# A decoder layer: every second head's P in tiles 4 to 7 transposed by DMA, one x1 buffer, context tiles every six pairs

### What is the reference?

```python
x = x + attn(layernorm(x))           # 16 heads of 64, 2 key/value heads, causal:
#   attn = softmax(q k^T / 8, masked);  o = attn @ v;  o @ wo^T
x = x + xattn(layernorm(x), ctx, mask)  # y = fp8(x) @ fp8(ctx) + mask, one scale per tensor: 448 / max|.|
x = x + ffn(layernorm(x))            # router softmax over 16 experts, each expert takes its top 256 tokens
```

### What was edited?

In wide tiles the second head of each pair (a "far" head) is no longer transposed on TensorE. ScalarE and VectorE write its P as two f16 halves into a new buffer `far`, and two DMA transposes on SyncE's queue put them into slot 1 of `pT`. Its product with v follows two units later, behind that of the next near head, and the two pairs in flight have their own halves of the PSUM bank of o. The 4 KB for `far` come from the second x1 buffer: x1 of the tile before is loaded at pair 1, and its statistics are taken in pairs 6 and 7 and at pair 0 of the next tile. All magnitudes of the context beyond the first two loads are spread over tiles 0 to 7 (`mags_at`) rather than 24 of them in the opening projection. The rounding of context tiles starts at tile 8, one every six pairs.

```diff
-        x1 = at("x1", [P, 2, D], F32, R1 + 52 * KB)
+        x1 = at("x1", [P, D], F32, R1 + 56 * KB)
+        far = at("far", [P, 2, L], F16, R1 + 52 * KB)
...
-        MAGS = 24
+        context_at = {QT * PAIRS + 6 * n: n for n in range(NT)}
...
+        def is_far(g):
+
+            t, u = unit_of(g)
+            return t % QT >= NARROW and u % 2 == 1
...
+        def values_in(g):
+
+
+            t, u = unit_of(g)
+            if g == 0:
+                return []
+            if t % QT < NARROW:
+                return [g - 1]
+            if u % 2 == 0:
+                return [g - 1] if t % QT == NARROW and u == 0 else []
+            return [g - 1, g - 2] if u > 1 or t % QT > NARROW else [g - 1]
...
+        mags_at = [(1, 2, 3, 5, 6, 7), (1, 2, 3, 5, 6, 7), (2, 3, 5, 6), (2, 3, 5, 6),
+                   (2, 3, 5, 6), (2, 3, 5, 6), (1, 2, 3, 5, 6), (1, 2, 3, 4, 5, 6, 7)]
...
             def load_x1(t):
-                if t >= 2:
-
-                    sp.wait_ge(x1_stored[t % 2], t // 2 * 16)
-                    sp.wait_ge(x1_max, t - 1)
-                sp.dma_start(x1[:, t % 2, :], x_rows[t * P:(t + 1) * P, :]).then_inc(x1_loaded[t % 2], 16)
+                if t:
+
+                    sp.wait_ge(x1_max, t)
+                    sp.wait_ge(x1_stored[(t - 1) % 2], ((t - 1) // 2 + 1) * 16)
+                sp.dma_start(x1[:], x_rows[t * P:(t + 1) * P, :]).then_inc(x1_loaded[t % 2], 16)
...
+            def transpose_far(g):
+
+                width = (unit_of(g)[0] % QT + 1) * P
+                sp.wait_ge(far_lo, far_n[g] + 1)
+                sp.wait_ge(pv_done, pv_n[g - 2])
+                for hl in range(2):
+                    sp.dma_start(pT[:, 1, hl, 0:width // P, :], far[:, hl, 0:width], transpose=True).then_inc(far_loaded, 16)
...
+                for p in range(PAIRS):
+                    pair = t * PAIRS + p
+                    if i >= NARROW:
+                        transpose_far(first_unit(t) + 2 * p + 1)
...
+                    if p == 1 and t:
+                        if t > 1:
+                            load_x1(t - 1)
+                        transpose_o(t - 1, 1)
+                    if context_of(pair, 5) is not None:
+                        n = context_of(pair, 5)
+                        store_cq(n)
+                        if n + 1 < NT:
+                            load_ctx(n + 1)
+                    if p == 5:
+                        if b < B - 1:
+                            transpose_x(t)
+                            if t + 1 < (B - 1) * QT:
+                                load_xa(t + 1)
+                        transpose_o(t, 0)
+                    if p == 6 and t:
+                        store_x1(t - 1)
+                    if (t, p) in mag_n and mag_n[t, p] + 2 < NT + DT:
+                        load_mag(mag_n[t, p] + 2)
...
-                prob_transposes(g)
+                if not is_far(g):
+                    prob_transposes(g)
...
-                if g:
-                    values(g - 1)
+                for v in values_in(g):
+                    values(v)
...
+            def far_high(g):
+
+                width = (unit_of(g)[0] % QT + 1) * P
+                act.wait_ge(prob_ready, heads_at(g))
+                if far_n[g]:
+                    act.wait_ge(far_loaded, 32 * far_n[g])
+                A(far[:, 0, 0:width], prob[:, 1, 0:width], ACT.Copy, scale=P_SCALE).then_inc(far_hi, 1)
...
+            def far_low(g):
+
+                width = (unit_of(g)[0] % QT + 1) * P
+                dve.wait_ge(far_hi, far_n[g] + 1)
+                V.scalar_tensor_tensor(out=far[:, 1, 0:width], in0=prob[:, 1, 0:width], scalar=P_SCALE, in1=far[:, 0, 0:width],
+                                       op0=ALU.mult, op1=ALU.subtract).then_inc(far_lo, 1)
...
                     for g in [g0 + p] if i < NARROW else [g0 + 2 * p, g0 + 2 * p + 1]:
+                        if is_far(g):
+                            far_low(g)
                         if g + 2 <= LAST and not batch_end(g):
                             row_max(g + 2)
-                        prob_low(g)
+                        if not is_far(g):
+                            prob_low(g)
...
             for et in range(PAIRS):
                 split_q(0, 0, et)
-                for k in range(3):
-                    tile_max(3 * et + k)
```

More of the change, by code:

```diff
@@ L289, in decoder_layer @@
         pv_done = sem("pv_done")
+        far_hi = sem("far_hi")
+        far_lo = sem("far_lo")
+        far_loaded = sem("far_loaded")
         rinv_ready = sem("rinv_ready")
@@ L376, in tile_groups @@
             if i >= NARROW and b == B - 1:
-                return [("o", 0, (1, 2, 3)), ("o", 1, (4, 5, 6))]
+                return [("o", 0, (1, 2, 3)), ("o", 1, (4, 5))]
             q = 2 * (i % NARROW)
@@ L444, in decoder_layer, with context_of, pair_of, pv_pair @@
         LAST = B * UNITS - 1
[L445 to L449, removed]
-        MAGS = 24
+        context_at = {QT * PAIRS + 6 * n: n for n in range(NT)}
+        def context_of(pair, after):
+            return context_at.get(pair - after)
+        def is_far(g):
+            t, u = unit_of(g)
+            return t % QT >= NARROW and u % 2 == 1
+        near_n = {}
+        far_n = {}
+        for g in range(B * UNITS):
+            of = far_n if is_far(g) else near_n
+            of[g] = len(of)
+        def values_in(g):
[7 more added lines that the diff above has]
+            return [g - 1, g - 2] if u > 1 or t % QT > NARROW else [g - 1]
+        def pair_of(g):
+            t, u = unit_of(g)
+            return t * PAIRS + (u if t % QT < NARROW else u // 2)
+        pv_n = {}
+        heads = 0
+        for g in [v for g in range(B * UNITS) for v in values_in(g)] + [LAST]:
+            heads += 2 if unit_of(g)[0] % QT < NARROW else 1
+            pv_n[g] = heads
+        def pv_pair(pair):
+            g = first_unit(pair // PAIRS)
+            return pv_n[g + pair % PAIRS if pair // PAIRS % QT < NARROW else g + 2 * (pair % PAIRS) + 1]
+        mags_at = [(1, 2, 3, 5, 6, 7), (1, 2, 3, 5, 6, 7), (2, 3, 5, 6), (2, 3, 5, 6),
+                   (2, 3, 5, 6), (2, 3, 5, 6), (1, 2, 3, 5, 6), (1, 2, 3, 4, 5, 6, 7)]
+        mag_n = {}
+        for t in range(QT):
+            for p in mags_at[t]:
+                mag_n[t, p] = len(mag_n)
+        assert len(mag_n) == NT + DT
         final_order = [5, 6, 0, 7, 8, 1, 9, 10, 2, 11, 12, 3, 13, 14, 4] + list(range(15, NT))
@@ L550, in _ @@
             load_xa(0)
-            for n in range(MAGS):
+            for n in range(2):
                 load_mag(n)
@@ L555, in _ @@
                 b, i = divmod(t, QT)
[L556 to L588, removed]
+                for p in range(PAIRS):
+                    pair = t * PAIRS + p
+                    if i >= NARROW:
+                        transpose_far(first_unit(t) + 2 * p + 1)
+                    if b == B - 1 and i == NARROW and p == 0:
+                        sp.wait_ge(qk_done, len(qk_n))
+                        sp.wait_ge(v_done, len(v_n))
+                        sp.dma_start(w_st[:], expert_w[0:4 * P, :].rearrange("(t p) n -> p t n", p=P)).then_inc(we_loaded[0], 16)
+                    if b == B - 1 and i == NARROW and p == 3:
+                        load_batch(0)
+                        load_x1l(2, 2)
+                        load_x1l(3, 3)
+                    if b == B - 1 and NARROW < i < QT - 1 and p == 0:
+                        load_we(2 * (i - NARROW) + 2)
+                        load_we(2 * (i - NARROW) + 3)
+                    if p == 1 and t:
[17 more added lines that the diff above has]
+                        load_mag(mag_n[t, p] + 2)
@@ L597, in _ @@
             load_x1l(1, 1)
+            load_x1(NT - 1)
             transpose_o(NT - 1, 1)
@@ L807, in values @@
                     pe.wait_ge(v_lo, v_n[b, 1 if i else 0] + 1)
-                pair = t * PAIRS + (u if i < NARROW else u // 2)
-                if (i < NARROW or u % 2 == 0) and pair:
+                pair = pair_of(g)
+                if is_far(g):
+                    pe.wait_ge(far_loaded, 32 * far_n[g] + 32)
                     pe.wait_ge(o_ready, pair)
+                else:
+                    pe.wait_ge(pT_lo, 2 * near_n[g] + 2)
+                    pe.wait_ge(o_ready, pair if i < NARROW or i == NARROW and u == 0 else pair - 1)
+                at = pair % 2 * P
                 if i < NARROW:
                     for j in range(2):
-                        head_values(i, j, lambda hl, k: pT[:, g % 2, hl, 4 * j + k, :])
+                        head_values(i, j, at, lambda hl, k: pT[:, g % 2, hl, 4 * j + k, :])
                 else:
-                    head_values(i, u % 2, lambda hl, k: pT[:, g % 2, hl, k, :])
+                    head_values(i, u % 2, at, lambda hl, k: pT[:, g % 2, hl, k, :])
             def o_step(bank, w, half, d):
@@ L1056, in exponentials @@
                 act.wait_ge(ebias_ready, heads_at(g))
+                if g >= 2 and is_far(g - 2):
```

(64 more changed lines are left out.)

46 lines of the change are left out of this document (22 added, 24 removed).

### Where does the old version spend its time?

The page is one execution under the profiler, slowest core; times in us unless marked ns, Lnnn a source line. Parts: engine busy times, 40 slices in busy tenths (PEclk is TensorE's granted clock), DMA queues, the critical chain, the costliest instruction groups (busy, mean ns, idle before and its releaser), DMA issues.

```text
span 2247.8 us, 45955 instructions
## 1 busy us (share of the span) xinstructions
PE 2065.2 (92%) x18372; PEld 1277.9 (57%) x18402; DVE 1822.1 (81%) x3572; ACT 1323.7 (59%) x2866; POOL 425.6 (19%) x313
## 2 busy tenths in 40 slices
PE   4948999998899999999999998999995899999997
PEld 3525666666466666646666664666673455555543
DVE  7757898887788888778888876779997999994569
ACT  5326677776667777666777765578883444442111
POOL 0000012212311222332111131311310000002059
PEclk8969999999999999999999999999998999999999
DMA  7243532223242222223322222124214457531087
GB/s 283 71 154 94 119 100 62 62 62 74 64 118 67 62 62 76 72 67 90 95 63 62 62 62 48 44 80 160 63 53 159 141 178 210 155 104 44 1 289 272
DMA packets 212807, 230.68 MB, mean 103 GB/s; under 512 B 162032, under 2 KB 162160, under 8 KB 212592
## 3 DMA queue, kind: packets, MB, share of 16 engines
q1 hardware_dynamic: 212592, 227.73, 35.0%
HBM read 130.17 MB, written 59.77 MB: 84 GB/s over the span
## 4 chain that ended last, share of the span: by engine, by line
PE 51%; DVE 22%; ACT 10%; issue 6%; DMA 2%; POOL 0%; SPq 0%; DVEq 0%; ACTq 0%
PE ps L789 5%; PE ps L918 4%; DVE pT L1455 4%; PE ps L954 4%; PE ps L955 3%; PE ps L956 3%; PE ps L725 3%; PE ps L727 3%; PE ps L726 3%; PE ps L754 3%; PE ps L757 3%; DVE unread L1439 3%; PE ps L822 2%; ACT prob L1064 2%; PE ps L824 2%
## 5 line engine op out<-in xcount | busy, mean ns | idle before, releaser
L1064 ACT ACTIVATE prob<-ps,ebias,sc 128x512 f32<-128x512 f32 (+7 forms) x512 | 424.6, 834 | 118.9 <-DVE unread L1439 83.2
L1455 DVE SCALAR_TENSOR_TENSOR pT<-ps,pT 128x384 f16<-128x384 f32 (+2 forms) x640 | 351.7, 591 | 76.0 <-ACT pT L1078 74.8
L1078 ACT ACTIVATE pT<-ps 128x384 f16<-128x384 f32 (+2 forms) x640 | 300.5, 524 | 85.4 <-PE ps L789 82.6
L1439 DVE TENSOR_SCALAR_CACHE_REDUCE unread<-ps,sc 128x640 fp8e4<-128x640 f32 (+3 forms) x256 | 275.5, 1076 | 67.9 <-PE ps L757 66.2
L754 PE MATMUL ps<-k_sb,q_sb 128*128 128x512 f16 (+3 forms) x768 | 251.3, 329 | 43.7 <-DVE q_sb L1399 18.6
L757 PE MATMUL ps<-k_sb,q_sb 128*128 128x512 f16 (+3 forms) x768 | 247.7, 328 | 0.0
L789 PE MATMUL ps<-id_f,prob 128*128 128x128 f32 x1664 | 232.6, 277 | 16.4 <-DVE pT L1455 15.0
L797 PE MATMUL ps<-v_sb,pT 128*128 128x64 f16 x2304 | 242.1, 193 | 5.6 <-ACT o_sb L1086 4.6
L798 PE MATMUL ps<-v_sb,pT 128*128 128x64 f16 x2304 | 242.2, 193 | 0.0
L799 PE MATMUL ps<-v_sb,pT 128*128 128x64 f16 x2304 | 242.2, 193 | 0.0
L797 PEld LDWEIGHTS ps<-v_sb,pT 128*128 128x128 f16 x2304 | 209.4, 98 | 50.6 <-ACT o_sb L1086 8.3
(11 more groups left out here) (237 smaller groups left out, 4323.2 us busy)
## 6 DMA issues: line engine op xcount, KB each, us to landing
cx<-in_ctx_dram SPq DMA_DIRECT2D x64, 512.0 KB, 4.3
x<-in_x_dram SPq DMA_DIRECT2D x32, 512.0 KB, 3.6
x_dram<-x SPq DMA_DIRECT2D x32, 512.0 KB, 3.2
x1l<-x_dram SPq DMA_DIRECT2D x32, 512.0 KB, 3.3
x_dram<-x1l SPq DMA_DIRECT2D x29, 512.0 KB, 2.6
x2l<-x_dram SPq DMA_DIRECT2D x28, 512.0 KB, 5.3
out_dram<-x2l SPq DMA_DIRECT2D x28, 512.0 KB, 4.1
xa<-in_x_dram SPq DMA_DIRECT2D x24, 512.0 KB, 4.5
```

Source lines behind the costliest of these rows:

```text
L1064: A(prob[:, slot, 512 * j:512 * j + width], src, ACT.Exp, scale=col(CEXP), bias=ebias[:, slot, j:j + 1], accum_out=rsum[:, h:h + 1]).then_ ...
L1078: A(pT[:, slot, 0, keys, :], psT[:, blocks, :], ACT.Copy, scale=P_SCALE).then_inc(pT_hi, 1)
L1439: V.tensor_scalar(unread[:, 0:(i + 1) * P], flat(src)[:, 0:(i + 1) * P], col(NEXP), LIMIT, ALU.mult, ALU.min, accum_out=ebias[:, slot, 0:1 ...
L1455: V.scalar_tensor_tensor(out=pT[:, slot, 1, keys, :], in0=psT[:, blocks, :], scalar=P_SCALE, in1=pT[:, slot, 0, keys, :], op0=ALU.mult, op ...
```

### What were the times without the change?

| | |
|---|---|
| Median of three runs | 2,249.07 us (2,248.7 to 2,249.57) |
| Profiled execution, its own time | 2,249.57 us |
| Span in the trace | 2,247.8 us |
| TensorE busy | 2,065.2 us, 92% of the span |
| VectorE busy | 1,822.1 us, 81% |
| ScalarE busy | 1,323.7 us, 59% |
| GpSimd busy | 425.6 us, 19% |
| TensorE's transposes of P in wide tiles (L789) | 1,664 |
| DMA transposes of x, two at a time | 2.6 us on SyncE's queue for two, 3.2 us from issue to landing |
| DMA transposes of o, two at a time | 2.5 us on the queue for two, 3.5 us to landing |
| Chain that ended last, by engine | TensorE 51%, VectorE 22%, ScalarE 10%, issue 6% |

### Did it help?

Run time went up by 4.9%.

The changed kernel took 2,357.01 us (median of four runs, 2,354.85 to 2,365.04) against 2,249.31 us in the same runs of the kernel before: a ratio of 1.0486, 95% interval 1.0461 to 1.0511. It is slower by 4.9%. The profiled execution has a span of 2,363.2 us.

A forecast was written before the change was run, and what follows sets the result against it. It took TensorE, busy 58.49 of 59 us, to bound the wide tiles, with VectorE the limit in batch 0's. Terms -27 + 5 - 8 - 41 = -71 us gave 2,178 us, between 2,140 and 2,222 us.

The forecast's parts named there:

- The opening projection: Opening projection: without the maxima between splits, the last split ends near 128 us, not 148.6; about 27 us less.
- The 5 us expected back in tiles 0 and 1: Tiles 0 and 1: maxima moved into tiles 0 to 7, at 1.22 us each, may cost 5 us there.
- the sum: Whole kernel: -27 + 5 - 8 - 41 = -71 us, so 2,178 us.
- the gain of 49 us in the wide tiles: Wide tiles: half of TensorE's transposes go, saving 8 of 23 us in batch 0, 41 of 68 in batches 1 to 3.
- the check whether a far head's transposes come in time: Wide tiles: 4.6 us to the last landing, next reading after 5 us (tile 4) or 6.5 (tile 7); tight in tile 4.
- The other side: Far transposes queue on SyncE and land late, TensorE stops about 1 us per far head, clock falls; 2,275 us; slower 0.10.

The follow-up runs named there:

- all heads near: The changed kernel without far heads: TensorE transposes every head again, the rest of the change stays; 2,264.50 us, 1.0080 against the kernel before.
- the idle transposes: Against the changed kernel without far heads: SyncE also issues 256 DMA transposes from a constant tile, their data unused until attention is over; 2,279.98 us.

### Why was the prediction wrong?

**The main cause.** Half of TensorE's transposes in the wide tiles went, and the kernel became slower by 108 us, since the engines then waited for the data of every second head, the far head, to come back through the DMA queue. With all heads transposed on TensorE again and all else of the change kept, the kernel took 2,264.50 us and not 2,357.01, so the far heads cost 92.5 us. The same 256 DMA transposes, issued at the same places with nothing waiting for what they wrote, cost 15.5 us of that. The other 77 us come with the waits for the data: ScalarE waited 171.6 us, in 102 of 128 far heads, for the transposes before to land. How these waits split was tried in the last batch's wide tiles alone, which far heads made 45.4 us longer (246.8 us, and 201.4 us with all heads near). There a second buffer `far` and a second slot of pT took 18.0 us off, a later start of the o projection 15.2 us, and both together 37.3 us.

**How the circle goes.** `far` is one buffer. ScalarE's high half (0.96 us in tile 6), VectorE's low half (1.10), the issue of the first transpose (1.22) and the landing of the second (2.95) follow one another, and the next high half must wait for the landing: 6.40 us for a pair, read from the chain of a kernel in which the exponentials were put ahead. As changed, ScalarE's exponential for TensorE's next unit stands behind that wait, and the chain goes through two units of TensorE too, 13.06 us for two pairs, 6.5 each. The last batch had no time for that: its fills are short, a pair of tile 6 had taken 5.9 us (47.3 us for eight), and its wide tiles went from 184.5 to 246.8 us. In the other batches a pair of tile 6 had taken some 7.1 us, more than the circle, and they lost 18 to 21 us each, 11 to 14 of them by far heads. That other transfers and waits on SyncE's queue lengthen the circle there until it holds up TensorE is argued, not shown.

**The opening projection was right.** It was said that taking 24 maxima, each behind a load, out of the opening would end it 27 us earlier. The splits came 5.18 us apart and not 8.3, and the first row maximum 28.6 us earlier. The 5 us expected back in tiles 0 and 1 were 1.4 us. The other narrow tiles lost 12.6 us and the stretch behind attention 8.3 us, for which the sum had no term; with all heads near the narrow tiles took 1.4 us more than before in all, and the stretch behind attention as long as before, so these losses come with the far heads too. By what path was not separated.

**The step that failed** is the gain of 49 us in the wide tiles (8 in batch 0 and 41 in the others), and in it the check whether a far head's transposes come in time. The wide tiles lost 121.6 us. The prediction had compared the delay of a far head, 4.6 us from the product that frees pT to the last landing, with the next reading of pT by TensorE a pair later, and found it tight but enough. The delay was well sized where nothing held the queue: the chain shows 1.22 us and 2.96 us. What was left out was the second one to wait for the landing. ScalarE writes the next far head into the same buffer during the near unit, one unit ahead of TensorE's reading, and in its fixed order the exponential follows. Counted along that way the prediction's own figures (transposes 4.6 us and two writes of about 1 us) give more than 6 us a pair, against 5.9 us that a pair of the last batch's tile 6 had taken. In the last batch, the only one in which it was tried, taking this wait away by second buffers gave back 18.0 of the 45.4 us that far heads cost its wide tiles. So the wait that was left out is a part of the loss that is shown, and the late o below is another. TensorE being busy for 58.49 of 59 us says that it was the limit before, but not what becomes the limit once a longer way is put beside it.

**The other side was named, and came larger.** It was said that the transposes might queue behind other transfers and land late, with 1 us lost in each far head and a clock that falls, for 2,275 us. The measured time is 82 us beyond that. TensorE's granted clock in the wide tiles did fall, from 0.99 or 1.00 to 0.95 in batches 0 and 1, 0.96 in batch 2 and 0.89 in batch 3. Behind the 6.9 us stop for o in tile 6 of the last batch the projection's matmuls are 0.43 us apart, at a granted clock of 0.50 (from 1,703.50 to 1,705.40 us), and 0.21 us apart at 1.00 (from 1,715 to 1,719 us). Both are matmuls of 512 columns, so these are the levels of 1.2 and 2.4 GHz.

**The late o was not in the prediction.** The second half of o is written and transposed at pair 1, while in tile 7 and in the last batch's wide tiles its projection starts at pair 1. TensorE stood still for it for 46.2 us, and for 17.8 us with all heads near and the rest of the change kept, so that most of this delay comes with the far heads as well. With the projection started at pair 2 the wait was 11.7 us and the kernel 2,338.72 us, 17 us less by the ratios. With two buffers `far` and two slots of pT, but the projection at pair 1, its stops in the last batch's wide tiles were still 26.0 us, and the kernel took 2,338.12 us; with both it took 2,317.94 us.

**The fixed part of a transfer.** The transposes of far heads are issued from SyncE and land after 3.0 us at the median, 2.7 us at a width of 640 and 3.2 us at 1,024. By these two widths some 1.9 us (an estimate) don't shrink with the size, so a slot must be planned by the landing and not by the bytes. The Trainium skill, page "DMA: Bandwidth & Descriptors", section "Anatomy of one DMA — SWDGE (gpsimd) path", puts the fixed cost of a transfer at about 2.0 us, most of it completion, for DMAs issued from GpSimd; the trace agrees with a part of that size for these, though they are issued elsewhere. The same page of the Trainium skill, section "Silent corruption: two transposing streams in flight at once", says that DMA transposes from two issuing streams can silently corrupt each other's data when they are in flight together; so no transposes were moved to ScalarE's queue here, and no run shows what that would do.

**What stays open.** With the second buffers and the later o projection the last batch's wide tiles still took 209.5 us, against 201.4 us with all heads near and 184.5 us before. VectorE was busy there for 177.6 us. Before the change it was busy for 169.8 of 184.5 us, so that even without any wait no more than some 15 us could have been gained in these tiles. How much of the rest is VectorE's order and how much SyncE's queue was not separated, and in batches 0 to 2 the second buffers were not tried, as only 216 bytes of SBUF were free. Nor was it separated why, with all heads near, the wide tiles take 39.8 us more than before. Only part of it is seen: four to seven maxima a tile in batch 0, and 17.8 us in all of stops for the late o. So the effect of the single x1 buffer and of the later context tiles was not measured by itself.

### What carries over to other kernels?

When work is moved from an engine to a DMA, follow the data round until the same buffer is written again, with every reader and with the order of the engine that writes it, and divide by the number of buffers: that is the shortest possible period, and it must be well below the period of before. Second buffers alone may not be enough: with two on both sides the last batch's wide tiles still took 228.8 us, as the stops for the transposed o stayed. A queue that issues transfers in a fixed order adds its other transfers and their waits to that circle. A kernel with the same transfers issued but their data needed by nobody separates what traffic costs from what latency costs.

### What was not expected of the hardware?

- 256 more DMA transposes raised the DMA share in the wide tiles of batch 2 from 0.26 to 0.60 without any loss of time there (245.2 us without them, 244.6 us with them), and batches 0 and 1 lost nothing either.
- Landings grew for some transfers and not for others. The transposes of x took 3.3 us at the median from issue to landing before and after, and those of far heads 3.0 us, with the DMA share at 0.54 to 0.66 in the wide tiles. Those of o, each from its own issue, went from 2.5 us at the median before (the table ahead has 3.5 us) to 3.6 us, with 2.8 us when all heads are near and 3.3 us when the idle transposes are added to that.
- In the opening projection TensorE's granted clock was 0.76 over 70 us before and 0.97 over 32 us after, with the maxima gone from between its groups. From 95 to 127 us, the same stretch in both, it was 0.89 and 0.97. The earlier end comes without any work saved on TensorE.
